# Two layers of a token transformer on one core: weighted values on four array positions, token norms in two passes

## The chip, the cores and the metric

The kernel runs on 1 core of one Trainium2 chip, as one launch. The metric is device time in microseconds (us) from start to end of the program. Before the change the median of 3 runs is 612.55 us (612.53 to 615.32).

## The reference, cut to what matters

64 clips of 7 tokens each (448 tokens, width 512) go through a patch embedding and two layers. Each layer is an attention with 16 heads of width 128 and a feed-forward part (FFN); the FFN's weights are quantised (ternary in layer 0, 4-bit in layer 1). What the change touches is the end of the token embedding, the first layer norm, and the product of attention weights and values:

```python
def layer_norm(x, gamma, beta, eps):
    mu = jnp.mean(x, axis=-1, keepdims=True)
    var = jnp.mean(jnp.square(x - mu), axis=-1, keepdims=True)
    return (x - mu) * jax.lax.rsqrt(var + eps) * gamma + beta
# token embedding
x = jnp.einsum('bpd,dh->bph', x, W) + b
h = layer_norm(x, g2, b2, EPS)
# attention of layer 0, on _layernorm(h)
attn = jax.nn.softmax(masked / jnp.sqrt(jnp.float32(d_head)), axis=-1)
z = jnp.einsum('biqp,biph->biqh', attn, v)
out = jnp.einsum('df,bqf->bqd', W_O, z_flat)
# attention of layer 1
out = jnp.einsum('bhqk,bhkd->bhqd', probs, v)
```

Attention is within a clip alone: position p of a clip sees the same clip's tokens.

## The kernel before, in words

**Layout.** The 448 tokens are four tiles (`TILES`) of 16 clips, 112 tokens each (`TT`). In tensors whose partitions are tokens of a tile ("slots"), a tile has 128 slots: four groups of 28 tokens (`GT`, four clips), each at a multiple of 32 (`GP`). The PSUM banks are `acc[0..3]`, in which all heads' outputs are summed, and `bq`, `bk`, `bv`, `bs`, the working banks (`bank` in the profile's rows; the profile leaves buffer numbers out).

**Engines.** There is no scheduler: each engine has its own program, written in order, and semaphores tie them together. `over_blocks` writes the first two heads out, loops over the middle ones in pairs, and writes the rest out. A wait stands in front of all that comes behind it on its engine.

**Attention on TensorE** (`head(n)`, n = 0 for layer 0 and 1 for layer 1; j is the head, s its parity, and work of head j-1 is placed inside head j):

1. in layer 1 and even heads, the rotary product for two heads (L1385)
2. queries into `bq` (L1367), wait for k_used, keys (L1373; in layer 1 one product, L1427)
3. wait for q_used, pt_ready, v_used, then `weigh_values` for head j-1 (L1322): one product for each tile, weights `vv` (128 slots x 128 of the head), moving `smT` (128 slots x 112 queries), into `bq`
4. values of head j into `bv` (layer 0: 16 products, L1379; layer 1: 4, L1439)
5. wait for k_used, scores (L1448): 16 products of 128 rows x 32 weight columns, 28 moving columns; in layer 1 and even heads also 32 rotary products (L1394) of 64 rows x 32 columns, on both row halves and two banks
6. `project` for head j-1: wait for z_used, four products (L1332) with moving `zT`, 448 columns.

The scores go to `bs` in layer 0, and to `bs` (even heads) or `bk` (odd) in layer 1.

**Attention on ScalarE** (L682 on): qT, kT, then zT of head j-1 out of `bq` in one copy (L687), vv (L689), and the exponential (L695). Behind the last head `last_z` copies zT in two halves of two tiles (L725), and `project_last` follows with one product for each tile (L1362).

**Softmax on VectorE** (`softmax`, L929 to L948). Its last instruction (L948) spreads the weights over a 128 x 112 block for each tile: `smQ` times `clip`, a mask that is 1 where slot and query are of the same group of 28 and the same clip. So `smT` is zero between slots and queries of different groups.

**The start.** `embed(t)` on TensorE (L1276) multiplies the normalised patches of tile t into `acc[t]`, and between its products stand the transposes of the next tile's patches. `embedded(t)` on VectorE adds the bias (L899), takes statistics, waits for GpSimd's power (`rstd`, L488), normalises (L865), multiplies by g2 (L904), adds b2 (L905), takes statistics again and writes -mean (`nmean`, L908). `norm_tokens(t)` on ScalarE turns -mean and rstd into a shift (L628) and writes xhat (L631). TensorE turns xhat into `acc[t]` (`turn_tile`, L1293), ScalarE copies it to xT (`turn1`, L642), and queries and values of head 0 for that tile follow (`by_tile`). Between statistics and normalisation `embedded(0)` and `embedded(1)` do other work of VectorE (`between`, patch_back); `embedded(2)` and `embedded(3)` have none.

## Time and profile before

| what | value |
|---|---|
| median of 3 runs | 612.55 us |
| profiled execution, its own time | 612.19 us |
| its span | 610.5 us |
| TensorE, matmuls busy | 591.4 us (97%) |
| TensorE, weight loads busy | 424.1 us |
| VectorE busy | 448.5 us (73%) |
| ScalarE busy | 275.9 us (45%) |
| GpSimd busy | 212.4 us (35%) |
| TensorE's clock granted, mean share | 0.997 |

The profile is that of one execution. PE is TensorE's matmuls, PEld its weight loads, DVE VectorE, ACT ScalarE, POOL GpSimd. A row of the timeline merges neighbouring instructions of one kind: start, how long the group lasts, engine, line, operation, result and operands, shape, count, and in brackets how long the engine had been idle ahead of it and what ended that.
### The profile page before, as it was taken

How to read it: one execution, taken by the hardware profiler on the slowest of the kernel's cores; microseconds unless marked ns; L12 is line 12 of the kernel's file. 1: busy time of each engine (PE TensorE's matmuls, PEld its weight loads, DVE VectorE, ACT ScalarE, POOL GpSimd, SP SyncE). 2: the span in 40 equal slices, each digit the busy share in tenths (PEclk: the TensorE clock that was granted, in tenths of full speed). 3: DMA queues.
4: the chain of work that ended last, by engine and by line, in shares of the span. 5: the costliest groups of instructions: out<-in, count | busy, mean ns of one | idle time of the engine just before them, and what ended most of it. 6: DMA issues, size and time to landing. Idle time of an engine off the chain costs nothing. (4 is left out here: it accounts for less than half of the span.)

```text
span 610.5 us, 11977 instructions
## 1 busy us (share of the span) xinstructions
PE 591.4 (97%) x4263; PEld 424.1 (69%) x4263; DVE 448.5 (73%) x853; ACT 275.9 (45%) x461; POOL 212.4 (35%) x176
## 2 busy tenths in 40 slices
PE   8998999999999999999999999999999999989996
PEld 4456677766677766668888887666666666558884
DVE  4886988788877677477655556678768778889985
ACT  2256344445544445464444324333333333567772
POOL 3220445554445544427644421000000000037994
PEclk9999999999999999999999999999999999999998
DMA  8931577555666554000320002253435334000001
GB/s 265 350 122 28 208 280 283 205 209 214 231 265 238 229 209 163 18 0 1 100 83 0 0 1 81 81 175 115 132 101 160 109 135 118 18 1 1 1 2 60
DMA packets 26268, 76.18 MB, mean 125 GB/s; under 512 B 7056, under 2 KB 7184, under 8 KB 26240
## 3 DMA queue, kind: packets, MB, share of 16 engines
q1 hardware_dynamic: 26240, 75.82, 36.3%
q8 instruction: 16, 0.26, 0.2%
q14 instruction: 12, 0.10, 0.1%
HBM read 74.79 MB, written 1.02 MB: 124 GB/s over the span
## 5 line engine op out<-in xcount | busy, mean ns | idle before, releaser
L1332 PE MATMUL acc<-zT,woring 128*128 128x448 f32 x240 | 98.2, 552 | 0.0
L488 POOL TENSOR_TENSOR rstd<-mv,half 112x1 f32<-112x1 f32 x32 | 17.6, 551 | 227.0 <-DVE mv L862 215.7
L1367 PE MATMUL bank<-xT,wring 128*128 128x384 f32 (+1 forms) x304 | 90.9, 441 | 0.6 <-ACT xT L642 0.6
L508 POOL TENSOR_TENSOR regB<-regB 128x1536 bf16<-128x1536 bf16 (+1 forms) x18 | 49.9, 2770 | 115.9 <-DVE regB L978 115.9
L1367 PEld LDWEIGHTS bank<-xT,wring 128*128 128x128 f32 x304 | 53.0, 190 | 34.6 <-issue 7.8
L1332 PEld LDWEIGHTS acc<-zT,woring 128*128 128x128 f32 x240 | 43.1, 189 | 34.6 <-issue 33.5
L1379 PE MATMUL bank<-wring,xT 128*128 128x128 f32 x512 | 60.5, 276 | 0.0
L1379 PEld LDWEIGHTS bank<-wring,xT 128*128 128x128 f32 x512 | 58.7, 192 | 0.0
L509 POOL TENSOR_TENSOR regA<-regB 128x1536 bf16 (+2 forms) x18 | 50.9, 2827 | 3.6 <-POOL regB L508 2.9
L929 DVE TENSOR_TENSOR smM<-bank,near 128x112 f32<-128x112 f32 x32 | 8.8, 274 | 54.7 <-PE bank L1448 33.3
L1373 PE MATMUL bank<-x_step,wring 128*128 128x384 f32 x128 | 43.9, 486 | 0.0
L1507 PE MATMUL bank<-xTlo,tring 128*128 128x448 f32 x120 | 43.9, 366 | 0.0
L1507 PE MATMUL bank<-xThi,tring 128*128 128x448 f32 x120 | 43.8, 365 | 0.0
L689 ACT ACTIVATE vv<-bank 128x512 f32<-128x512 f32 x32 | 19.1, 597 | 51.5 <-PE bank L1379 45.6
L1322 PEld LDWEIGHTS bank<-smT,vv 128*128 128x128 f32 x256 | 32.1, 191 | 13.4 <-ACT qT L682 10.1
L561 POOL TENSOR_TENSOR regB<-regB 128x448 f32<-128x448 f32 x32 | 36.0, 1158 | 0.0
L1373 PEld LDWEIGHTS bank<-x_step,wring 128*128 128x128 f32 x128 | 24.2, 190 | 16.7
L1322 PE MATMUL bank<-smT,vv 128*128 128x112 f32 x256 | 34.9, 279 | 0.8 <-ACT qT L682 0.5
L1631 PE MATMUL bank<-xThi,gu_w 128*128 128x448 f32 x86 | 33.0, 384 | 1.2 <-ACT regB L819 0.8
L682 ACT ACTIVATE qT<-bank 128x384 f32<-128x384 f32 x32 | 15.5, 485 | 38.9 <-PE bank L1367 38.9
L695 ACT ACTIVATE sm<-sm 128x28 f32<-128x28 f32 x32 | 7.2, 226 | 53.9 <-DVE sm L936 53.9
L1631 PE MATMUL bank<-xTlo,gu_w 128*128 128x448 f32 x86 | 31.4, 366 | 0.0
(194 smaller groups left out, 1223.8 us busy)
## 6 DMA issues: line engine op xcount, KB each, us to landing
wring<-wqkv SPq DMA_DIRECT2D x16, 768.0 KB, 4.9
regB<-wf SPq DMA_DIRECT2D x16, 768.0 KB, 6.4
wg<-wg SPq DMA_DIRECT2D x16, 768.0 KB, 8.0
regB<-words SPq DMA_DIRECT2D x128, 66.0 KB, 2.3
woring<-wo SPq DMA_DIRECT2D x32, 256.0 KB, 2.7
wring<-wq SPq DMA_DIRECT2D x16, 384.0 KB, 3.2
krT<-scales SPq DMA_DIRECT2D x16, 192.0 KB, 3.2
regB<-scales SPq DMA_DIRECT2D x16, 192.0 KB, 3.2
```

Source lines behind the costliest of these rows:

```text
L488: nc.gpsimd.tensor_tensor(rstd[:, t:t + 1], mv[:, t, 1:2], half[:, 0:1], ALU.pow).then_inc(rstd_ready, 1)
L508: link(nc.gpsimd.tensor_tensor(qr[:, cc], absw[s][:, cc], qd[:, cc], ALU.add))
L509: nc.gpsimd.tensor_tensor(wtern[:, bass.ds(j * 1536 + 512 * c, 512 * n)], qr[:, cc], sgnw[s][:, cc], ALU.mult).then_inc(tern_ready, n)
L561: nc.gpsimd.tensor_tensor(yT[:, o, :], yT[:, o, :], down[:, o, :], ALU.add).then_inc(y_added[o], 1)
L689: nc.scalar.activation(vv[s][:], bv[:, :].rearrange("p (t c) -> p t c", t=TILES), ACT.Copy).then_inc(a["v_used"], 1)
L1322: last = mm(b[:, tok(t)], vv[s][:, t, :], smT[:, t, :], start=True, stop=True)
L1332: last = mm(acc[o][:, 0:NT], woring[s][:, o * P:(o + 1) * P], zT[:], start=False, stop=at(j, HEADS - 2))
L1367: last = mm(packed(bq, tiles), w[:, k * P:(k + 1) * P], later((spread, dense)[n](xT[:, k, :], tiles)), start=(k == 0), stop=(k == KD - 1))
L1373: last = mm(bk[:, 0:NL], w[:, 512 + k * P:512 + (k + 1) * P], x_step[:, k, :], start=(k == 0), stop=(k == KD - 1))
L1379: last = mm(bv[:, t * DH:(t + 1) * DH], xT[:, k, slots(t)], w[:, 1024 + k * P:1024 + (k + 1) * P], start=(k == 0), stop=(k == KD - 1))
L1507: last = mm(bank[2 * s + c][:, 0:NT], tring[s][:, 512 * c + k * P:512 * c + (k + 1) * P], xs[:, k, :], start=(k == 0 and i == 0), stop=(k ...
L1631: last = mm(bank[r % 4][:, 0:NT], gu_w[:, g, c * F1 + j * P:c * F1 + (j + 1) * P], xs[:, g, :], start=(i == 0), stop=(i == 1))
```

## The change

`weigh_values` no longer multiplies a full 128 x 128 block for each tile. Groups 0 and 1 sit in slots 0 to 63 and groups 2 and 3 in slots 64 to 127, and between the two halves `smT` is zero. For each tile there are now four products of 64 slots x 64 columns of the head, with 56 moving queries: slot half h goes to its own bank (`bq` for h = 0, `bs` for h = 1; `bv` instead of `bs` and `bk` instead of `bq` for the last two tiles of the last head), column half c to its own 64 partitions. `smT` holds 56 columns a tile, with a mask `same` of 56 columns that GpSimd builds at the start in two copies. ScalarE copies zT in two instructions, the `bs` half first, and `last_z` has four. The scores that go to `bs` wait for the first of them. In layer 0 the values of tile 0 are moved ahead of the weighted values; in layer 1 one product of zeros with one column stands there.

`embedded` has two scalar_tensor_tensor passes, (x - mean) * g2 ahead of the wait for rstd and x * rstd + b2 behind it, in place of three. The last tile's xhat is written by VectorE, without nmean and ScalarE's two instructions. The counts of xhat_ready that others wait for are one lower accordingly.

```diff
@@ helpers
+        def z_bank(h, t, last_head):
+            return ((bk, bv) if last_head and t >= 2 else (bq, bs))[h]
...
@@ gpsimd, at the start
+            for h in range(2):
+                last = nc.gpsimd.tensor_copy(same[half_rows(h), :], clip[half_rows(h), h * HT:(h + 1) * HT])
+            last.then_inc(near_ready, 1)
+            pool.wait_ge(near_ready, 2)
@@ scalar, head
                     if not first(j):
                         act.wait_ge(a["pv_done"], j)
-                        nc.scalar.activation(zT[:], bq[:, 0:NT], ACT.Copy).then_inc(a["z_used"], 1)
+                        for h in (1, 0):
+                            nc.scalar.activation(zT_half(h, ALL_TILES), z_half(z_bank(h, 0, False), ALL_TILES),
+                                                 ACT.Copy).then_inc(a["z_used"], 1)
@@ scalar, last_z
-                for i, b in enumerate((bq, bk)):
-                    half_ = slice(i * 2 * TT, (i + 1) * 2 * TT)
+                for i in range(2):
+                    tiles = slice(2 * i, 2 * i + 2)
                     act.wait_ge(A[n]["pv_done"], HEADS + i)
-                    nc.scalar.activation(zT[:, half_], b[:, half_], ACT.Copy).then_inc(A[n]["z_used"], 1)
+                    for h in (1, 0):
+                        nc.scalar.activation(zT_half(h, tiles), z_half(z_bank(h, 2 * i, True), tiles),
+                                             ACT.Copy).then_inc(A[n]["z_used"], 1)
@@ scalar, tokens
             for t in range(TILES):
-                norm_tokens(t)
+                if t < TILES - 1:
+                    norm_tokens(t)
                 turn1(0, t)
@@ vector, embedded
                 r = stats(hid, t, EPS_TOK)
+                link(nc.vector.scalar_tensor_tensor(hid, hid, mv[:, t, 0:1], rows_b[0:TT, 1],
+                                                    ALU.subtract, ALU.mult))
                 between()
                 dve.wait_ge(rstd_ready, r)
-                link(normed(hid, hid, t))
-                link(nc.vector.tensor_tensor(hid, hid, rows_b[0:TT, 1], ALU.mult))
-                link(nc.vector.tensor_tensor(hid, hid, rows_b[0:TT, 2], ALU.add))
+                link(nc.vector.scalar_tensor_tensor(hid, hid, rstd[:, t:t + 1], rows_b[0:TT, 2],
+                                                    ALU.mult, ALU.add))
                 r = stats(hid, t, EPS_LN)
                 assert r == TILES + 2 * t + 2
+                if t == TILES - 1:
+                    dve.wait_ge(rstd_ready, r)
+                    normed(xhat[:, t, :], hid, t).then_inc(tok_last, 1)
+                    return
@@ vector, softmax
-                nc.vector.tensor_tensor(smT[:].rearrange("p t (g c) -> p t g c", c=GT),
-                                        smQ[:, :, 0:GT].unsqueeze(2).to_broadcast([P, TILES, GROUPS, GT]),
-                                        clip[:].rearrange("p (g c) -> p g c", c=GT).unsqueeze(1).to_broadcast(
-                                            [P, TILES, GROUPS, GT]), ALU.mult).then_inc(a["pt_ready"], 1)
+                nc.vector.tensor_tensor(smT[:, :, 0:HT].rearrange("p t (g c) -> p t g c", c=GT),
+                                        smQ[:, :, 0:GT].unsqueeze(2).to_broadcast([P, TILES, GROUPS // 2, GT]),
+                                        same[:].rearrange("p (g c) -> p g c", c=GT).unsqueeze(1).to_broadcast(
+                                            [P, TILES, GROUPS // 2, GT]), ALU.mult).then_inc(a["pt_ready"], 1)
@@ tensor, weigh_values
-                pe.wait_ge(A[n]["pt_ready"], j + 1)
-                pe.wait_ge(A[n]["v_used"], j + 1)
                 last_head = at(j, HEADS - 1)
                 for t in range(TILES):
-
-                    b = bk if last_head and t >= 2 else bq
-                    last = mm(b[:, tok(t)], vv[s][:, t, :], smT[:, t, :], start=True, stop=True)
+                    for h in range(2):
+                        b = z_bank(h, t, last_head)
+                        for c in range(2):
+                            last = mm(b[half_rows(c), t * HT:(t + 1) * HT],
+                                      vv[s][half_rows(h), t, half_rows(c)], smT[half_rows(h), t, 0:HT],
+                                      start=True, stop=True)
@@ tensor, head
                     if not first(j):
+                        pe.wait_ge(a["pt_ready"], j)
+                        pe.wait_ge(a["v_used"], j)
+                        if n == 0:
+                            values(w, 0)
+                        else:
+                            mm(bq[0:TT, 0:1], zeros[:, 0:TT], zeros[:, 0:1], start=True, stop=True)
                         weigh_values(n, j - 1, ps)
-                        pe.wait_ge(a["v_used"], j)
...
                     pe.wait_ge(a["k_used"], j + 1)
+                    if not first(j) and (n == 0 or s == 0):
+
+                        pe.wait_ge(a["z_used"], 2 * j - 1)
```

On TensorE, inside the loop of the first attention (L1373 keys, L1322 weighted values, L1379 values, L1448 scores; the names in brackets are the semaphores waited for), before:

```order
L1373 MATMUL bank<-x_step,wring 128x384 [waits k_used0]
L1373 MATMUL bank<-x_step,wring 128x384 x3
L1429 REGISTER_ALU
L1322 MATMUL bank<-smT,vv 128x112 [waits v_used0,pt_ready0,q_used0]
L1322 MATMUL bank<-smT,vv 128x112 x3
L1379 MATMUL bank<-wring,xT 128x128 [waits v_used0]
L1379 MATMUL bank<-wring,xT 128x128 x15
L1448 MATMUL bank<-kT,qT 32x28 [waits k_used0]
```

and with the change (there L1408, L1355, L1414 and L1493):

```order
L1408 MATMUL bank<-x_step,wring 128x384 [waits k_used0]
L1408 MATMUL bank<-x_step,wring 128x384 x3
L1464 REGISTER_ALU
L1414 MATMUL bank<-wring,xT 128x128 [waits v_used0,pt_ready0,q_used0]
L1414 MATMUL bank<-wring,xT 128x128 x3
L1355 MATMUL bank<-smT,vv 64x56 x16
L1414 MATMUL bank<-wring,xT 128x128 x12
L1490 REGISTER_ALU [waits k_used0]
L1493 MATMUL bank<-kT,qT 32x28 [waits z_used0]
```

Four of the sixteen products of values have moved ahead of the weighted values and carry their waits; the scores have a wait for z_used.

On TensorE in the second attention, an even head behind the loop (L1427 or L1462 keys, L1439 or L1481 values), before:

```order
L1427 MATMUL bank<-x_step,wring 128x384 [waits logit_ready1,k_used1]
L1322 MATMUL bank<-smT,vv 128x112 [waits v_used1,pt_ready1,q_used1]
L1322 MATMUL bank<-smT,vv 128x112 x3
L1439 MATMUL bank<-wring,latT 128x128 [waits rope_used,v_used1]
L1439 MATMUL bank<-wring,latT 128x128 x3
L1448 MATMUL bank<-kT,qT 32x28 [waits k_used1]
```

and with the change:

```order
L1462 MATMUL bank<-x_step,wring 128x384 [waits logit_ready1,k_used1]
L1471 MATMUL bank<-zeros 112x1 [waits v_used1,pt_ready1,q_used1]
L1355 MATMUL bank<-smT,vv 64x56 x16
L1481 MATMUL bank<-wring,latT 128x128 [waits rope_used]
L1481 MATMUL bank<-wring,latT 128x128 x3
L1493 MATMUL bank<-kT,qT 32x28 [waits z_used1,k_used1]
```

The product of zeros takes over the waits.

On VectorE, the last tile of the embedding, before:

```order
L899 TENSOR_TENSOR hidden<-acc,regB 112x512 [waits acc_done]
L860 BN_STATS st<-hidden 112x6 [waits dve_step]
L861 BN_AGGR mv<-st 112x2 [waits dve_step]
L862 TENSOR_SCALAR mv<-mv 112x1 [waits dve_step]
L865 TENSOR_SCALAR hidden<-hidden,mv,rstd 112x512 [waits rstd_ready]
L904 TENSOR_TENSOR hidden<-hidden,regB 112x512 [waits dve_step]
L905 TENSOR_TENSOR hidden<-hidden,regB 112x512 [waits dve_step]
L860 BN_STATS st<-hidden 112x6 [waits dve_step]
L861 BN_AGGR mv<-st 112x2 [waits dve_step]
L862 TENSOR_SCALAR mv<-mv 112x1 [waits dve_step]
L908 TENSOR_SCALAR nmean<-mv 112x1
L988 TENSOR_TENSOR x_step<-xT 128x1536 [waits xT_ready,near_ready]
```

and with the change:

```order
L926 TENSOR_TENSOR hidden<-acc,regB 112x512 [waits acc_done]
L887 BN_STATS st<-hidden 112x6 [waits dve_step]
L888 BN_AGGR mv<-st 112x2 [waits dve_step]
L889 TENSOR_SCALAR mv<-mv 112x1 [waits dve_step]
L928 SCALAR_TENSOR_TENSOR hidden<-hidden,mv,regB 112x512
L932 SCALAR_TENSOR_TENSOR hidden<-hidden,rstd,regB 112x512 [waits rstd_ready,dve_step]
L887 BN_STATS st<-hidden 112x6 [waits dve_step]
L888 BN_AGGR mv<-st 112x2 [waits dve_step]
L889 TENSOR_SCALAR mv<-mv 112x1 [waits dve_step]
L892 TENSOR_SCALAR xhat<-hidden,mv,rstd 112x512 [waits rstd_ready]
L1020 TENSOR_TENSOR x_step<-xT 128x1536 [waits xT_ready,near_ready]
```

One large pass stands ahead of the wait for rstd, and the engine itself writes xhat.

## Rows read from the trace of the kernel before

**Rows 1.** The page, busy time of TensorE's matmuls: us, share of the span, records.

```profile
PE 591.4 (97%) x4263; PEld 424.1 (69%) x4263; DVE 448.5 (73%) x853; ACT 275.9 (45%) x461; POOL 212.4 (35%) x176
```

**Rows 2.** Timeline of TensorE, first attention: start, us, engine, line, operation, count, idle before.

```profile
153.78 2.74 PE L1373 MATMUL bank<-x_step,wring 128*128 128x384 f32 x8
156.36 1.04 PE L1322 MATMUL bank<-smT,vv 128*128 128x112 f32 x8
157.24 3.75 PE L1379 MATMUL bank<-wring,xT 128*128 128x128 f32 x32
160.92 0.46 PE L1448 MATMUL bank<-kT,qT 128*32 128x28 f32 x32
161.30 2.90 PE L1332 MATMUL acc<-zT,woring 128*128 128x448 f32 x7
```

**Rows 3.** Timeline, second attention, an even head: weight loads (PEld) and matmuls (PE).

```profile
410.08 0.97 PEld L1322 LDWEIGHTS bank<-smT,vv 128*128 128x128 f32 x8 [0.55 <-ACT qT L682]
...
411.06 1.07 PE L1439 MATMUL bank<-wring,latT 128*128 128x128 f32 x8
...
412.06 0.46 PE L1448 MATMUL bank<-kT,qT 128*32 128x28 f32 x32
...
412.45 0.75 PE L1394 MATMUL bank<-krT,qrT 64*32 64x28 f32 x64
...
413.13 3.27 PE L1332 MATMUL acc<-zT,woring 128*128 128x448 f32 x8
```

**Rows 4.** Timeline of the start: TensorE's embedding, then the chain of tile 3.

```profile
9.88 3.66 PE L1276 MATMUL acc<-regA 128*112 128x512 f32 x8 [1.34 <-DMA regA<-w_tok]
...
29.06 12.18 PE L1276 MATMUL acc<-regA 128*112 128x512 f32 x28
...
41.80 0.68 DVE L899 TENSOR_TENSOR hidden<-acc,regB 112x512 f32<-112x512 f32 x1
...
43.69 0.55 POOL L488 TENSOR_TENSOR rstd<-mv,half 112x1 f32<-112x1 f32 x1 [1.24 <-DVE mv L862]
...
44.28 0.55 DVE L865 TENSOR_SCALAR hidden<-hidden,mv,rstd 112x512 f32<-112x512 f32 x1 [0.67 <-POOL rstd L488]
...
45.59 0.69 DVE L905 TENSOR_TENSOR hidden<-hidden,regB 112x512 f32<-112x512 f32 x1
...
47.49 0.55 POOL L488 TENSOR_TENSOR rstd<-mv,half 112x1 f32<-112x1 f32 x1 [3.25 <-DVE mv L862]
...
48.46 0.81 ACT L631 ACTIVATE xhat<-hidden,nmr,rstd 112x512 f32<-112x512 f32 x1
...
49.33 0.60 PE L1293 MATMUL acc<-ident,xhat 112*128 112x112 f32 x4 [1.39 <-ACT xhat L631]
```

**Rows 5.** Timeline of TensorE, end of layer 0's FFN: passes of one column.

```profile
347.16 0.73 PE L1545 MATMUL bank<-ones,krT 128*112 128x1 f32 x6
347.75 0.47 PE L1488 MATMUL acc<-tring,hhi 128*112 128x512 f32 x1
```

**Rows 6.** Windows, loads of L1448 (scores), then L1394 (rotary): stretch, us, busy (count).

```profile
412.00:412.13 0.13, 0.07 (x10) 1.00 0.00 0
...
412.00:412.28 0.28, 0.22 (x29) 1.00 0.00 0
...
412.40:412.47 0.07, 0.02 (x4) 1.00 0.00 0
...
412.40:412.56 0.16, 0.11 (x27) 1.00 0.00 0
...
412.40:413.00 0.60, 0.55 (x64) 1.00 0.00 0
```

**Rows 7.** Copies to zT by line: count, duration ns least/median/most, first and last start.

```profile
L687 ACT ACTIVATE zT<-bank x30: 544/544/545, 64.2 to 525.1; 128x448 f32<-128x448 f32 x30
...
L725 ACT ACTIVATE zT<-bank x4: 357/357/358, 259.3 to 532.2; 128x224 f32<-128x224 f32 x4
```

**Rows 8.** Groups by line and shape, VectorE: count, busy us, mean ns.

```profile
L1234 DVE SCALAR_TENSOR_TENSOR xhat<-bank,rstd,hidden 112x512 f32<-112x512 f32 x4 | 3.0, 743 | 0.0
```

More of the change, by code:

```diff
@@ L1437, in phase @@
                     for t in range(TILES):
+                        if n == 0 and t == 0:
+                            continue
                         if n == 1:
@@ L1462, in attention @@
                 heads_back(n, 1)
+                pe.wait_ge(A[n]["pt_ready"], HEADS)
+                pe.wait_ge(A[n]["v_used"], HEADS)
                 weigh_values(n, HEADS - 1, 1)
```

26 lines of the change are left out of this document (18 added, 8 removed).

## The prediction

> **What bounds the kernel now.** I read the page first, then the stretches that the change touches. TensorE is busy for 97% of the span [rows 1], so a pass that it no longer makes counts, but the busy share doesn't say what a pass costs; that has to be read from starts. A float32 product is recorded as two passes, each a weight load and a matmul, so "x8" is four products.
>
> In the first attention the groups of TensorE follow each other without a gap: weighted values (the four products that the change replaces) from 156.36 to 157.24, values to 160.92, scores to 161.30 [rows 2]. TensorE alone sets the pace there. In the second attention it does stand still once a head: the load of the weighted values had been idle for 0.55 us until ScalarE had copied qT [rows 3]. That wait lies ahead of the change and stays.
>
> At the start, between 41 and 54 us, TensorE turns one normalised tile after the other. It waits 1.39 us for the fourth tile, xhat(3) [rows 4], which hangs on a chain of VectorE, GpSimd and ScalarE work.
>
> **What a pass and a change of shape cost.** Weighted values: 8 passes of 128x128 weights and 112 columns in 0.88 us [rows 2], 0.110 each. The 32 passes of the values take 3.68 us [rows 2]: 32 x 0.112 and 0.10 more. The eight of the second attention take 1.00 [rows 3]: 8 x 0.112 and, again, 0.10. In both cases the scores follow, whose weights are 32 columns wide: going over from full weights to a narrower shape costs 0.10. Behind an idle stretch the same 8 passes take 0.98 [rows 3] instead of 0.88, so a first load that nothing hides costs 0.10. A pass that moves a single column still takes 0.59/6 = 0.098 [rows 5]: the load sets the price, some 0.11 for 128 weight columns, and the moving columns hide behind it.
>
> The scores (32 passes on four column positions) take 0.39 until the rotary scores begin [rows 3]. Their loads start at 19 per 0.15 us [rows 6], 7.9 ns each, or 31.6 ns for one round over four positions, just above a quarter of the full load's 0.11. So 32 passes are 0.25 us, and the other 0.14 is the way out, to the next shape.
>
> **Part 1, weighted values as 64x64.** Four full products (8 passes) become 16 products (32 passes) on four positions: two row halves, two column halves. A round is one pass on each position, there are 8 rounds, and a round costs a 64-column load: half of 0.110 is 0.055, twice the scores' 31.6 ns is 0.063; I take 0.059, so 0.47 for eight. This needs the two row halves to load at the same time. The scores don't show that, the rotary scores do: they run on two row halves and four column positions, and 23 of their loads start within 0.09 us [rows 6], 3.9 ns each, twice the rate of one row half. Later 37 loads need 0.44 us, 12 ns each; I need no more than one in 14.7 ns (0.059/4).
>
> To the 0.47 come the way in, 0.10, the way out, 0.14, and an exposed first load of the full passes behind, 0.09 (0.10 less the part that the way out holds): 0.80 against 0.88 to 0.89. Every saving by the smaller array is nearly eaten by two more changes of shape. **First attention: 0.09 for each of 15 heads, -1.3.** The tile of values that is moved ahead of them costs nothing: same passes, and their wait for v_used stood behind the weighted values before.
>
> In the second attention nothing is moved ahead; a bfloat16 product of one column stands there. It starts behind the idle stretch, so it pays the exposed load, 0.10, and then the way in, 0.10, with nothing to overlap. So 0.20 + 0.47 + 0.14 + 0.09 = 0.90 against 0.98. **Second attention: 0.08 for each of 15 heads, -1.2.**
>
> **Part 2, what hangs on the two banks.** ScalarE copies zT in two instructions of 224 columns, 0.36 each [rows 7], instead of one of 0.54: 0.18 more for a head. In the first attention the scores now wait for the first copy, but twelve products of values, 2.7 us, stand between. In the second, in even heads alone, 0.90 us of values stand between, while pv_done, the hop to ScalarE and one copy need about 0.2 + 0.05 + 0.36 = 0.6. The projection waits for both copies, about 1.0, with values and scores (1.3) between. All hidden; the cover that is thinnest is 0.3 us in even heads. VectorE's last product of the softmax halves to 224 columns, some 0.2 us less, but pt_ready came long before it was needed: nothing. The last head of each attention has no such cover: its products save 0.09, but the first projection waits for two copies of 112 columns instead of one of 224: by the two rows 0.27 each against 0.36, and as much as 0.15 more. **+0.1 for both together.**
>
> **Part 3, token norms.** VectorE begins tile 3 at 41.80, when it is through with tile 2, while embed(3) ends at about 41.24 [rows 4]. Each tile loses one pass: three of 0.55, 0.69 and 0.69 behind the wait for rstd become one ahead of the wait and one behind it, of 0.74 each by the nearest row of that kind [rows 8]. Tiles 0 to 2 together are over 2 us shorter, so tile 3 starts when embed(3) is done, near 41.3: 0.5 earlier. Within it: the power on GpSimd starts 1.89 after the first pass, as before (41.80 to 43.69), at 43.2; the new first pass hides behind it and the second ends at 44.5. From the end of the last pass to the second power it is 1.2 us (46.28 to 47.49), so that power ends at 46.25, and VectorE then normalises itself, 0.55, where before there were the hop to ScalarE, nmr and 0.81 of xhat. xhat(3) is there at 46.9 instead of 49.27. TensorE can't use all of it: it was busy until 49.33 - 1.39 = 47.94. **-1.4**, all of the idle time. Tiles 1 and 2 don't get earlier: their copies alternate on ScalarE behind the turn of tile 0. The x_step pass of VectorE and the qT copy follow the last turn and shift with it. Two more small copies stand ahead of GpSimd's first power, but the first product of the embedding waits 1.34 us for the token weights [rows 4], which covers them. Nothing.
>
> **Sum:** -1.3 - 1.2 + 0.1 - 1.4 = -3.8. The profiled execution took 612.19 us, so 608.4; the median of the three runs is 612.55, 0.36 more. Forecast 608.7 for a median.
>
> **Bounds.** The round of four is not in the trace. Lowest: loads that start as in the first stretch of the rotary scores, 0.053 a round, with an exposed load of 64 instead of 128 columns: 0.09 less for a head, 2.8 us, hence 606. Highest within this case: each change of shape 0.03 dearer because rows change too, 2 us, hence 610.7.
>
> **The rivals.**
>
> Rival 1, the shape brings nothing: ScalarE's two copies or the dearer changes of shape take the 2.4 us back (0.1 for a head decides it) and only the start is saved: 611 to 613. For it: thin cover in even heads, and an estimate that is a difference of two near numbers. Against: covers counted above.
>
> Rival 2, slower: the two row halves don't load side by side. Then there are 16 rounds, 0.94 instead of 0.47, and each of 32 heads loses 0.47: 608.7 + 15 = 623.7. It decides above 0.55 us for the rounds, where the gain in attention is gone. Against it stand the 23 loads in 0.09 us; for it, that over the whole group 64 passes still need 0.68 us [rows 3], which is no more than twice the scores' price.
>
> Rival 3, slower: load and move of one row half exclude each other. Moving costs 0.047 for 56 columns (a pass of 384 columns takes 2.58/8 = 0.322, from 153.78 to 156.36 [rows 2]); 8 x (0.055 + 0.047) = 0.82 instead of 0.47, so 11 us more: 620. The scores speak against it, with 31.6 ns a round for a load of 27 (a quarter of 0.11) and a move of 23 (28 columns). By the Trainium skill (TensorE: Matmul & The Clock Gate, Part 3, The mechanism) a weight load overlaps matmuls in flight only where its row group differs; by that rule it would be this rival, since two positions here share each row half, and the sum would be 620 instead of 608.7. The trace disagrees for the full array and for the scores, so I give it little.
>
> **How the numbers follow.** A change below 0.5% (3.1 us) is about what a measurement can't tell from none: 609.5 to 615.6. Forecast case 0.75, of which 0.52 fall below 609.5 (its centre is 0.8 below the edge) and 0.23 above; rival 1 0.11, same; rival 2 0.07, rival 3 0.04, others that are slower 0.03. So faster 0.52, same 0.34, slower 0.14. The range takes the forecast's bounds and rival 1 and leaves rivals 2 and 3 out: 605.9 to 613.5.
>
> **What would show it.** From the first pass of the 64x64 group to the next full group 0.70 us (0.47 + 0.14 + 0.09), with four starts per 0.059; over 1.1 us is rival 2 or 3: loads in pairs, or loads that start only when moves end. In the first attention, moved values, 64x64 group and the three other tiles together 4.48 instead of 4.56. In the second the idle time ahead of the one-column product stays 0.55. The idle time ahead of the fourth turn is gone, and TensorE turns it near 47.9; if it still waits, part 3 failed. If the scores wait for ScalarE's zT, rival 1 is at work.

## The result, and the profile after

| | before, run beside it | after | ratio (95% interval) |
|---|---|---|---|
| the changed kernel | 613.93 us (4 runs) | 607.75 us (606.38 to 609.34) | 0.9903 (0.9881 to 0.9925) |
| the same once more | 612.51 us (26 runs) | 606.72 us (605.73 to 608.02) | 0.9914 (0.9885 to 0.9942) |

The forecast was 608.7 us within 605.9 to 613.5. The change took 5.3 to 6.0 us off by the ratios (5.8 to 6.2 by the medians) where 3.8 were forecast. One of the 26 runs took 1202.5 us at a full clock; it is left out of the ratio, and without it the median is 612.44. The changed kernel's profiled execution took 609.34 us, with a span of 607.6 and a granted clock of 0.997.

The page gives TensorE 5046 matmul records instead of 4263 and 589.4 us of busy time instead of 591.4 [rows 1]; that row doesn't show where 5 us went:

```profile
PE 589.4 (97%) x5046; PEld 417.8 (69%) x5046; DVE 435.2 (72%) x849; ACT 276.7 (46%) x493; POOL 213.8 (35%) x178
```

**First attention.** The timeline of TensorE, same head as [rows 2] (start, length, engine, line, what, count):

```profile
154.72 1.05 PE L1414 MATMUL bank<-wring,xT 128*128 128x128 f32 x8
155.70 0.69 PE L1355 MATMUL bank<-smT,vv 64*64 64x56 f32 x32
156.32 2.94 PE L1414 MATMUL bank<-wring,xT 128*128 128x128 f32 x24
159.20 0.46 PE L1493 MATMUL bank<-kT,qT 128*32 128x28 f32 x32
```

Read from start to start: the 64x64 group takes 0.62 us; the values ahead of it and behind it 0.98 and 2.88, where the 24 passes behind cost 24 x 0.112 and 0.19. From 154.72 to 159.20 it is 4.48, where [rows 2] had 4.56. The gain of 0.08 is what is left of a group that is 0.26 shorter.

**Second attention**, a head with rotary scores, all engines' rows that matter (PEld is the weight loads):

```profile
408.16 0.81 PE L1462 MATMUL bank<-x_step,wring 128*128 128x384 f32 x2
...
408.36 0.49 ACT L704 ACTIVATE qT<-bank 128x384 f32<-128x384 f32 x1 [2.09 <-PE bank L1402]
408.90 0.13 PEld L1471 LDWEIGHTS bank<-zeros 128*112 128x112 bf16 x1 [0.55 <-ACT qT L704]
...
409.04 0.69 PE L1355 MATMUL bank<-smT,vv 64*64 64x56 f32 x32
...
409.66 1.16 PE L1481 MATMUL bank<-wring,latT 128*128 128x128 f32 x8
409.80 0.60 ACT L710 ACTIVATE zT<-bank 128x224 f32<-128x224 f32 x2 [0.30 <-PE bank L1355]
...
410.75 0.45 PE L1493 MATMUL bank<-kT,qT 128*32 128x28 f32 x32
```

(Lines that aren't needed are left out at "...".) The 0.55 stands, as forecast. From the end of that idle time (408.90) to the scores (410.75) it is 1.85; in [rows 3] it was 1.98 (410.08 to 412.06). ScalarE begins the two copies of zT at 409.80, 0.14 behind TensorE's first pass of the values, and has both at 410.40, before the scores begin.

Two places are not like that head. In the first period of the second attention, ahead of the first weighted values, TensorE waits for VectorE's `smT` and not for qT. Before the change:

```profile
377.14 0.62 DVE L948 TENSOR_TENSOR smT<-smQ,clip 128x448 f32<-128x448 f32 x1
...
377.83 0.97 PEld L1322 LDWEIGHTS bank<-smT,vv 128*128 128x128 f32 x8 [0.87 <-ACT qT L682]
```

and after:

```profile
376.50 0.39 DVE L980 TENSOR_TENSOR smT<-smQ,same 128x224 f32<-128x224 f32 x1
...
376.96 0.13 PEld L1471 LDWEIGHTS bank<-zeros 128*112 128x112 bf16 x1 [0.63 <-ACT qT L704]
```

Both loads start 0.07 behind the end of VectorE's product (377.76 and 376.89); the profile names qT, whose copy had ended 0.37 and 0.12 before the load. That product is now 0.23 shorter, and so is this one period, on top of what the group gives. Behind the last head of the first attention, TensorE now waits for ScalarE's copies:

```profile
257.44 1.11 PE L1397 MATMUL acc<-woring,zT 128*112 128x512 f32 x2 [0.30 <-ACT zT L750]
```

Before, it went on from the weighted values to this projection without idle time.

**The start.** The timeline of VectorE, GpSimd and TensorE for tile 3, against [rows 4]:

```profile
43.60 0.74 DVE L928 SCALAR_TENSOR_TENSOR hidden<-hidden,mv,regB 112x512 f32<-112x512 f32 x1
43.76 0.99 POOL L510 TENSOR_TENSOR rstd<-mv,half 112x1 f32<-112x1 f32 x1 [1.93 <-DVE mv L889]
44.85 0.75 DVE L932 SCALAR_TENSOR_TENSOR hidden<-hidden,rstd,regB 112x512 f32<-112x512 f32 x1 [0.51 <-POOL rstd L510]
...
47.40 0.55 DVE L892 TENSOR_SCALAR xhat<-hidden,mv,rstd 112x512 f32<-112x512 f32 x1 [0.66 <-POOL rstd L510]
...
48.35 0.55 PE L1327 MATMUL acc<-ident,xhat 112*128 112x112 f32 x4
```

The new passes take 0.74 and 0.75, as estimated from [rows 8]. The power on GpSimd takes 0.99 where it took 0.55 [rows 4], and VectorE waits 0.51 for it. TensorE turns the fourth tile without idle time ahead of it; xhat(3) has been there since 47.95, so 0.4 us of slack are left.

**Stretch by stretch.** Starts read from the timelines of six profiled executions, in us. "Turns" is from the first tile's turn to the fourth's, "to scores" from there to the first scores, "middle" from the 16th head's scores to the first scores of the second attention (last heads and the first FFN), "rest" from the last scores to the start of the last matmul:

| | turns | to scores | attention 1 | middle | attention 2 | rest |
|---|---|---|---|---|---|---|
| before | 8.25 | 8.09 | 195.99 | 119.61 | 152.84 | 78.56 |
| changed | 6.69 | 8.04 | 194.74 | 121.27 | 150.85 | 78.50 |
| changed, again | 6.70 | 8.04 | 194.66 | 119.67 | 150.80 | 78.62 |
| products alone | 8.72 | 9.73 | 194.67 | 119.67 | 150.79 | 79.34 |
| norms alone | 6.70 | 8.04 | 195.98 | 119.61 | 152.83 | 79.27 |
| no product of zeros | 6.70 | 8.04 | 194.58 | 121.28 | 152.19 | 79.24 |

What the change did itself is in columns 1, 3 and 5: 1.6, 1.3 and 2.0 us, 4.9 in all. The middle is 0.06 longer where no low clock falls into it. The table leaves out what lies ahead of the first turn: it comes at 41.08 in the kernel before and between 39.18 and 42.02 in the ten executions with the new norms, with other waits on the way (the one near 20 us is 0.71 to 1.98 us long), so the whole spans of two executions can differ by as much without the change. The entries 9.73, 121.27 and 121.28 are 1.6 to 1.7 above their neighbours, and 79.2 to 79.3 is 0.7 above. They are another thing: a granted clock of 0.50 for 3.4 us. The windows of the changed kernel where it happens in the middle stretch (from, to and length; then busy time and number of instructions of PE, PEld, DVE, ACT and POOL; then the granted clock and two numbers on DMA):

```profile
262.00:264.00 2.00, 1.12 (x8) 0.70 (x8) 1.32 (x7) 1.62 (x3) 1.10 (x2) 1.00 0.00 0
264.00:266.00 2.00, 1.66 (x12) 1.31 (x13) 1.98 (x4) 1.71 (x5) 0.00 (x0) 0.98 0.00 0
266.00:268.00 2.00, 2.00 (x11) 2.00 (x11) 2.00 (x5) 1.99 (x4) 0.00 (x0) 0.50 0.00 0
```

TensorE had been busy for 1.12 and 1.66 of two stretches of 2 us, at a clock of 1.00; its idle times there are 0.69 and 0.50 us, the same in every execution. Then it works without a gap at 0.50, which is 1.2 GHz. The work around it is the same in the second execution, where the clock stayed at 1.00.

### The profile page after: what moved, and what is told of

Read it like the earlier page. It is cut to its first block and busy times, and to the rows that moved or that the text cites. A ratio compares the mean times of both kernels' runs of the same rounds, so it can differ in the third digit from the quotient of the medians.

```text
span 607.6 us, 13607 instructions
## 1 busy us (share of the span) xinstructions
PE 589.4 (97%) x5046; PEld 417.8 (69%) x5046; DVE 435.2 (72%) x849; ACT 276.7 (46%) x493; POOL 213.8 (35%) x178
## 5 line engine op out<-in xcount | busy, mean ns | idle before, releaser
L510 POOL TENSOR_TENSOR rstd<-mv,half 112x1 f32<-112x1 f32 x32 | 19.3, 604 | 222.7 <-DVE mv L889 211.5
L1414 PE MATMUL bank<-wring,xT 128*128 128x128 f32 x512 | 64.4, 278 | 0.4 <-ACT qT L704 0.4
L1414 PEld LDWEIGHTS bank<-wring,xT 128*128 128x128 f32 x512 | 60.9, 192 | 5.6 <-ACT qT L704 1.0
L1408 PE MATMUL bank<-x_step,wring 128*128 128x384 f32 x128 | 43.9, 486 | 0.0
L1408 PEld LDWEIGHTS bank<-x_step,wring 128*128 128x128 f32 x128 | 24.2, 190 | 16.7
L1231 DVE SCALAR_TENSOR_TENSOR regB<-bank,sc_f,regB 128x448 f32<-128x448 f32 x44 | 27.6, 678 | 4.1 <-PE bank L1678 2.2
L706 ACT ACTIVATE kT<-bank 128x384 f32<-128x384 f32 x32 | 15.7, 492 | 31.1 <-PE bank L1408 27.1
```

The costliest lines, as they stand in the source:

```text
L510: nc.gpsimd.tensor_tensor(rstd[:, t:t + 1], mv[:, t, 1:2], half[:, 0:1], ALU.pow).then_inc(rstd_ready, 1)
L1231: nc.vector.scalar_tensor_tensor(b if r >= 6 else part_sum, b, scale_of(j, c * KD + g), part_sum, ALU.mult, ALU.add).then_inc(dve_took, 1)
L1408: last = mm(bk[:, 0:NL], w[:, 512 + k * P:512 + (k + 1) * P], x_step[:, k, :], start=(k == 0), stop=(k == KD - 1))
L1414: last = mm(bv[:, t * DH:(t + 1) * DH], xT[:, k, slots(t)], w[:, 1024 + k * P:1024 + (k + 1) * P], start=(k == 0), stop=(k == KD - 1))
```

## Experiments

**1. The changed kernel again, and each of its two parts alone.** "Products alone" has the new `weigh_values` and the old token norms; "norms alone" the reverse.

```diff
@@ products alone: vector, embedded (and xhat of the last tile by ScalarE, the counts of xhat_ready as before)
-                link(nc.vector.scalar_tensor_tensor(hid, hid, mv[:, t, 0:1], rows_b[0:TT, 1], ...))
                 between()
                 dve.wait_ge(rstd_ready, r)
-                link(nc.vector.scalar_tensor_tensor(hid, hid, rstd[:, t:t + 1], rows_b[0:TT, 2], ...))
+                link(normed(hid, hid, t))
+                link(nc.vector.tensor_tensor(hid, hid, rows_b[0:TT, 1], ALU.mult))
+                link(nc.vector.tensor_tensor(hid, hid, rows_b[0:TT, 2], ALU.add))
```

> The changed kernel as it is, for a narrower interval. Theory A (the two traces compared without the stretch in which the clock was halved): 1.0 us from the start, 1.3 from the first attention, 2.0 from the second, so 4.3 below the kernel before, ratio 0.993. Theory B (something beyond the parts that were changed, such as a halved clock behind the last head of layer 0 that falls on one kernel more often than on the other): the ratio stays near 0.990 and executions of both kernels fall into groups some 1.5 to 3 us apart.

> The 64x64 products with the old token norms (three passes, xhat of the last tile by ScalarE). Theory A: 3.3 us below the kernel before, ratio 0.9946; the first attention 0.08 a head shorter and the second 0.13, TensorE again idle 1.4 us before the turn of tile 3. Rival (the gain of the median comes from the start): ratio 0.998 or above.

> The new token norms with the old weighted values. Theory A: 1.0 to 1.4 us below the kernel before, ratio 0.998; the idle time before the fourth turn gone, both attentions as before to 0.02 us a head. Rival (the start is worth more than the trace shows): ratio 0.995 or below.

Measured against 612.51 us: again 606.72, 0.9914; products alone 608.64, 0.9946 (0.9923 to 0.9968), -3.3 us; norms alone 609.79, 0.9964 (0.9947 to 0.998), -2.2 us. They add up to -5.5 by the ratios, the whole gave -5.3 and -6.0, with intervals of 1 us and more on each. The traces are sharper: each stretch of the changed kernel is, to 0.1 us, that of the part alone that touches it, if the low clock is set aside, so the two parts don't touch each other. By the table the products take 3.2 to 3.4 us out of the two attentions, and the norms 1.6 to 2.0 out of the turns. The repeat of the changed kernel does not decide between its two theories: 0.9914 lies between 0.993 and 0.990, and its interval holds both. The products alone came at the 0.9946 that was expected, but with 1.87 us of idle time and not 1.4; the norms alone came between their theory (0.998) and its rival (0.995), with the idle time gone and both attentions unchanged.

The profiled execution of products alone shows what the wait ahead of the fourth turn can do besides. Its timeline, and the windows around it:

```profile
49.92 0.60 PE L1319 MATMUL acc<-ident,xhat 112*128 112x112 f32 x4 [1.87 <-ACT xhat L653]
```

```profile
50.00:52.00 2.00, 2.00 (x15) 2.00 (x16) 0.79 (x1) 1.44 (x2) 0.00 (x0) 0.76 0.00 0
52.00:54.00 2.00, 2.00 (x11) 2.00 (x11) 2.00 (x2) 2.00 (x3) 0.00 (x0) 0.50 0.00 0
```

TensorE is idle for 1.87 us, and behind it the clock is 0.50 for 3.4 us: that is the 9.73 in the table instead of 8.04. Of the three traces with the old norms two show it there (this one and experiment 4's, with 1.87 and 1.86 us of idle time; the kernel before, with 1.39, does not), of the ten with the new norms none. Over all executions, the mean granted clock was 0.996 or less in 36 of 60 of the kernel before, in 15 of 24 of the other two kernels with the old norms, and in 23 of 70 of those with the new; the means are 0.9961, 0.9959 and 0.9974. Of the kernel before, the seven executions at 0.992 took 614.4 us in the mean and the six at 1.000 took 611.1, so a difference of 0.0013 is worth some 0.5 us by estimate. It is a rough measure: part of the low clock falls behind the last matmul, where it costs nothing (in the trace of the kernel before all of it does, from 607.2 on). That the idle time calls the lower clock is the reading that fits; the runs show the two together and don't prove it.

**2. Is the way in worth a product of zeros?** In both layers the waits sit on an instruction of TensorE that only adds to a semaphore; no full product is issued ahead of the group.

```diff
@@ tensor, head
-                        if n == 0:
-                            values(w, 0)
-                        else:
-                            mm(bq[0:TT, 0:1], zeros[:, 0:TT], zeros[:, 0:1], start=True, stop=True)
+                        pe.sem_inc(lead_sem, 1)
                         weigh_values(n, j - 1, ps)
...
                     for t in range(TILES):
-                        if n == 0 and t == 0:
-                            continue
```

> The changed kernel without a full-shape product between the waits and the 64x64 group: in layer 1 the product of one column is gone, in layer 0 tile 0 of values stands behind the group again; an instruction of TensorE's queue carries the waits. Theory A (the way in costs 0.10 only behind full-shape work that is still running; behind the idle wait for qT it costs nothing): layer 1 saves 0.14 a head, 2.1 us in all, layer 0 the same to 0.03 a head; ratio to before 0.990. Rival (the full product hides something, a start of the queue or the first loads of the halves): no gain or a loss in layer 1, ratio 0.993 or above.

Measured: 609.02 us, 0.9939 (0.9914 to 0.9963). No gain; that it is slower than the changed kernel is not clear, as the intervals overlap and these executions had the lower mean clock (0.9964 against 0.9985). In the first attention the period of a head is 13.14 instead of 13.13, so tile 0 of the values ahead of the group gains nothing worth naming. The timeline of TensorE in the second attention:

```profile
408.76 0.81 PE L1463 MATMUL bank<-x_step,wring 128*128 128x384 f32 x2
409.59 0.69 PE L1356 MATMUL bank<-smT,vv 64*64 64x56 f32 x32
410.21 1.16 PE L1477 MATMUL bank<-wring,latT 128*128 128x128 f32 x8
411.30 0.45 PE L1489 MATMUL bank<-kT,qT 128*32 128x28 f32 x32
```

From the key product (x_step) to the scores it is 2.54 instead of 2.59: the product of zeros costs 0.05 us, not the 0.14 between its start and the group's (408.90 to 409.04). The group starts 0.83 behind the key product here, and the zeros started 0.74 behind it: the other 0.09 fits a first load that is exposed whatever comes first. Fifteen times 0.05 would be 0.7 us. Its trace shows 1.4 us more for the second attention instead, by two holes within the rotary scores, of which the changed kernel's trace has none:

```profile
391.55 0.32 PE L1430 MATMUL bank<-krT,qrT 64*32 64x28 f32 x23 [1.08 <-issue]
```

No operation that the trace shows releases them ("issue"). They take 1.08 and 0.92 us and are in heads 2 and 14 (of 0 to 15), the first and the last even head with a group of weighted values; why they come with this edit stays open.

**3. The order of the row halves, and a group twice.** In the first kernel all products of row half 0 stand ahead of all of row half 1; in the second the group is issued twice in each of 30 heads.

```diff
@@ row halves in turn: tensor, weigh_values
-                for t in range(TILES):
-                    for h in range(2):
+                    for h in range(2):
+                        for t in tiles:
@@ twice: tensor, head
+                        for t in range(TILES):
+                            ... the sixteen products once more ...
                         weigh_values(n, j - 1, ps)
```

> The changed kernel with the same sixteen products for a head in another order: all of row half 0 first, then all of row half 1, so that neighbouring products alternate between two positions, not four. Theory (a round of four costs one 64-column load, 58.4 ns, because the four positions load side by side): the same 32 passes now go in 16 rounds of two, 0.93 us instead of 0.47, so +0.47 for each of 32 heads, 606.7 + 15 = about 622 us, and starts come every 29 ns. Rival (a start costs 14.6 ns whatever its position): nothing changes, 606.7 us. A middle case, where loads of the other row half are taken ahead of their turn, lies between and shows an uneven grid of starts.

> The changed kernel with the 64x64 group issued twice in each of the 30 heads of the loops (the second writes the same values again). Theory: the second group pays its eight rounds alone, 8 x 58.4 ns = 0.47 us, and no change of shape, so 30 x 0.47 = 14.0 us more: about 620.7 us. If the changes of shape were cheap and the rounds dear (the group's 0.62 us from its first start to the next full group all rounds), it would be 30 x 0.62 = 18.6 us more: 625.3 us.

Measured against 612.9 us: in turn 614.83, 1.003 (1.0008 to 1.0052), 8.1 us above the changed kernel's 606.72 (the kernel before, run beside them, was 0.4 higher than beside the first series); twice 620.43, 1.0115 (1.0086 to 1.0145), 13.7 above it where 14.0 were expected. First attention, row halves in turn:

```profile
155.54 0.96 PE L1352 MATMUL bank<-smT,vv 64*64 64x56 f32 x32
156.43 2.94 PE L1417 MATMUL bank<-wring,xT 128*128 128x128 f32 x24
```

and with the group twice (L1475, then L1355):

```profile
158.77 0.69 PE L1475 MATMUL bank<-smT,vv 64*64 64x56 f32 x32
159.28 0.65 PE L1355 MATMUL bank<-smT,vv 64*64 64x56 f32 x32
159.86 2.39 PE L1414 MATMUL bank<-wring,xT 128*128 128x128 f32 x19
```

A second group adds 159.86 - 158.77 - 0.62 = 0.47 us: eight rounds of 0.058, and the first group's other 0.15 is the change of shape, paid once. In turn, the group takes 0.89, 0.27 more, and the periods of nearly all heads grow by 0.25 to 0.28; 0.27 x 30 is the 8.1 us, and the two attentions of its trace are 8.0 us longer. The expected 0.47 would have needed 16 rounds; 0.89 - 0.15 is 12.7 of them. In the list of single starts two passes start every 0.058 us (0.10 between the first two rounds) until 0.29 us after the first; then four start in three of the next four rounds; then two again. A position takes a new pass every 0.058 us, so four in a round must be of both row halves. By the trace the first pass of row half 1 starts before the last three rounds of row half 0 (the trace doesn't name positions; this is read from the spacing). So neither "a start costs 14.6 ns wherever it is" nor "strictly in order" holds: products of the other row half begin ahead of their turn, but only some, which is the middle case that was named.

**4. Two column positions alone.** The kernel before, each product cut in two column halves: 128x64 weights, 112 moving columns, one bank.

```diff
@@ tensor, weigh_values
-                    last = mm(b[:, tok(t)], vv[s][:, t, :], smT[:, t, :], start=True, stop=True)
+                    for c in range(2):
+                        half_ = slice(c * 64, (c + 1) * 64)
+                        last = mm(b[half_, tok(t)], vv[s][:, t, half_], smT[:, t, :], start=True, stop=True)
```

> The kernel before with each weighted-values product cut in two column halves (128x64 weights, 112 moving columns, two positions, one bank), nothing else changed: 16 passes in eight rounds of two. Theory (load and move of different passes overlap, the longer of the two sets a round): moving 112 columns takes 0.322/384 x 112 = 0.094 us against a load of 0.055 to 0.058, so a group is 8 x 0.094 = 0.75 and some 0.33 for the changes of shape, 1.08 instead of 0.88: +0.2 for a head, 6 us over the kernel before, near 618 us. Rival (the load alone sets a round, 0.058): 0.47 + 0.33 = 0.80, -0.1 for a head, near 609.5 us. Second rival (load and move of a position exclude each other): 8 x 0.15 = 1.2 and 0.33, +0.65 for a head, near 633 us.

Measured: 617.19 us, 1.0063 (1.0044 to 1.0082), 4.3 above the kernel before. First attention:

```profile
160.15 0.99 PE L1324 MATMUL bank<-smT,vv 128*64 128x112 f32 x16
161.07 3.84 PE L1381 MATMUL bank<-wring,xT 128*128 128x128 f32 x32
164.84 0.46 PE L1450 MATMUL bank<-kT,qT 128*32 128x28 f32 x32
```

The group takes 0.92: eight rounds of 0.096 (the single starts) and 0.15. A move of 112 columns was estimated at 0.094, so the move sets the round and the load of the next pass hides behind it; the two add up nowhere. In the first attention the period of a head grows by 0.23, close to the 0.2 expected: 0.13 in the group and the values behind it (4.69 instead of 4.56), and 0.09 on the way in, as the keys ahead take 2.67 (157.48 to 160.15) instead of 2.58. In the second the period grows by 0.02 to 0.03 alone, where the way in lies behind the idle stretch. The forecast of 6 us for this kernel came to 3.3 in the two attentions of the trace, with 3.2 us more by two stretches at the lower clock. What makes the change pay is the 56 columns of two row halves, not the narrower weights.

**5. Filling the idle 0.55 us.** Values of the second attention issued ahead of the wait for qT, in the seven heads in which their bank is free.

```diff
@@ tensor, head
+                    early = 2 if n == 1 and s == 0 and not first(j) else 0
+                    if early:
+                        pe.wait_ge(rope_used, u + 1)
+                        for t in range(early):
+                            mm(bv[:, t * DH:(t + 1) * DH], latT[:, slots(t)], w[:, 640:768], start=True, stop=True)
                     pe.wait_ge(a["q_used"], j + 1)
...
-                    for t in range(TILES):
+                    for t in range(early, TILES):
```

> The changed kernel with two of the four tiles of values issued ahead of the wait for qT in the even heads of the second attention (seven of them), where TensorE stood idle for 0.55 us. Theory: two tiles are 0.45 us of full passes that fill the idle time, so it falls to about 0.1; but only 0.45 us of values are then left between the 64x64 group and the scores, less than the 0.6 us that pv_done, the hop and ScalarE's first copy of zT need, so the scores start to wait 0.15 to 0.2 us. Net 0.25 to 0.3 for a head, 7 heads: about 2 us less, 604.8 us. Rival 1 (the wait for zT takes all of it back): 606.7 us. Rival 2 (the first copy comes in time): -3.1 us, 603.6 us.

Measured: 606.18 us, 0.9888 (0.9863 to 0.9913). In the trace:

```profile
405.00 0.81 PE L1462 MATMUL bank<-x_step,wring 128*128 128x384 f32 x2
405.65 0.61 PE L1468 MATMUL bank<-wring,latT 128*128 128x128 f32 x4
...
406.19 0.69 PE L1355 MATMUL bank<-smT,vv 64*64 64x56 f32 x32
406.81 0.71 PE L1487 MATMUL bank<-wring,latT 128*128 128x128 f32 x4
407.45 0.46 PE L1499 MATMUL bank<-kT,qT 128*32 128x28 f32 x32
```

The idle time is gone, and the gain is 0.15 us for a head (11.10 instead of 11.25 from its predecessor's scores), 1.0 us in all. The early values start at 405.65, 0.65 behind the key product's start, and in the changed kernel the product of zeros stood 0.74 behind it (408.90 and 408.16). So of the "0.55 idle" of the loads 0.09 was time in which TensorE did nothing: the rest was covered by two passes that moved 384 columns each. Two more runs asked whether the wait for zT hid a further gain: one tile early, and one tile early with a second in the place of the zeros.

```diff
@@ one tile early
-                    early = 2 if n == 1 and s == 0 and not first(j) else 0
+                    early = 1 if n == 1 and s == 0 and not first(j) else 0
@@ and without zeros
+                        elif s == 0:
+                            mm(bv[:, DH:2 * DH], latT[:, slots(1)], w[:, 640:768], start=True, stop=True)
```

> The changed kernel with one of the four tiles of values issued ahead of the wait for qT in the even heads of the second attention (seven of them); the run with two tiles took 2.45 us from the key product to the scores of such a head, the changed kernel 2.59. Theory: most of the 0.55 us of idle loads was no lost time, because the two passes of x_step ahead of it still move their 384 columns (0.65 us from their start, and the next pass stood 0.74 behind that start), so there is only some 0.09 us of true gap and 0.1 us of an exposed first load to be had, whatever the number of tiles; with one tile the 0.09 us that the scores then waited for zT go away too: 2.36 us, 0.23 for a head, 7 heads, -1.6 us against the changed kernel. Rival (the 0.55 us is lost time and a tile fills 0.22 of it, and the scores waited for something else with two tiles): the gap shrinks by a tile's 0.22 and the first load stays exposed, 2.45 us or more, no better than with two tiles, -1.0 us or less.

> As the run with one tile early, and in those seven heads the product of zeros goes too: the second tile of values stands in its place, behind the wait, and carries it. Theory: the product of zeros costs 0.10 us where it stands behind full passes (0.14 and 0.21 from its start to the group's in the two kinds of head), while the scores wait about 0.09 us for zT because only two tiles are left behind the group: the two cancel, 2.35 us from key product to scores, -1.6 us against the changed kernel. Rival (the zeros cost nothing, as the run without them in 15 heads suggests, 0.02 for a head): then only the wait for zT is added, 2.45 us, -1.0 us.

Measured against 611.85 us: 606.36, 0.9918 (0.9899 to 0.9938), and 605.9, 0.9917 (0.989 to 0.9943). The last one's trace:

```profile
405.55 0.81 PE L1462 MATMUL bank<-x_step,wring 128*128 128x384 f32 x2
...
407.99 0.46 PE L1501 MATMUL bank<-kT,qT 128*32 128x28 f32 x32
```

All three take 2.44 to 2.45 from the key product to the scores, where the changed kernel takes 2.59. The scores never waited for zT, not even with two tiles behind the group (0.64 = 4 x 0.112 and the usual 0.19). So the wait for zT that all three forecasts counted on is not there. The rivals of the last two named the 2.45 us that came, but for reasons that don't hold: 0.55 us of lost time in the one, a wait for zT in the other. What is saved is the 0.09 of true gap and 0.04 to 0.05 of the way in (0.10 from the zeros to the group with one tile early, where it was 0.14 behind the wait); a tile ahead of the group costs the 0.22 that it saves behind it, and the product of zeros nothing once full passes stand ahead of it. The versions are 1.0 us better than the changed kernel in the trace; their times don't tell them from it.

**6. The slower power on GpSimd.** For tiles 2 and 3 the first pass stands behind the wait for rstd.

```diff
@@ vector, embedded
+                if t < 2:
                     link(nc.vector.scalar_tensor_tensor(hid, hid, mv[:, t, 0:1], rows_b[0:TT, 1], ...))
                 dve.wait_ge(rstd_ready, r)
+                if t >= 2:
+                    link(nc.vector.scalar_tensor_tensor(hid, hid, mv[:, t, 0:1], rows_b[0:TT, 1], ...))
```

> The changed kernel with the first of the two token-norm passes of tiles 2 and 3 moved behind the wait for rstd, so that VectorE stands still while GpSimd takes the power. Theory (the power runs slower because VectorE's pass runs beside it, 0.99 against 0.55 us): the power of these tiles goes back to 0.55 us, VectorE waits about 0.8 instead of 0.51 and both passes of 0.75 follow: 0.3 us later for each of the two tiles, the fourth turn 0.3 to 0.6 us later behind the third, start of the first scores 0.3 to 0.6 later, about 607 us. Rival (the power took 0.99 for a reason of its own): it still takes 0.99, VectorE waits 1.25, and each tile ends 0.75 later, up to 1.5 us in all, about 608 us.

Measured: 608.02 us, 0.9934 (0.9911 to 0.9956). The timeline of VectorE and GpSimd:

```profile
42.62 0.55 POOL L510 TENSOR_TENSOR rstd<-mv,half 112x1 f32<-112x1 f32 x1 [2.10 <-DVE mv L889]
43.20 0.75 DVE L934 SCALAR_TENSOR_TENSOR hidden<-hidden,mv,regB 112x512 f32<-112x512 f32 x1 [0.66 <-POOL rstd L510]
```

The power is back at 0.55: the pass beside it had made it 0.44 slower. The same execution holds the counter-case. Tiles 0 and 1 keep their pass ahead of the wait, and their powers take 0.99:

```profile
31.05 0.99 POOL L510 TENSOR_TENSOR rstd<-mv,half 112x1 f32<-112x1 f32 x1 [1.24 <-DVE mv L889]
```

It is not any pass of VectorE that does it. In the changed kernel's trace the bias addition, 0.68 us with one operand in a PSUM bank, ran from 36.33 to 37.01, and the power that started at 36.43 beside it took 0.55. VectorE waits 0.66 for it and then runs both passes, so xhat(3) comes some 0.28 later, but the start does not: turns 6.69 and to scores 8.05, as in the changed kernel, since the slack of 0.4 takes it. That the fourth turn would be 0.3 to 0.6 later was wrong. The time came at the rival's 608 us, and the trace speaks against the rival: the 1.3 us above the changed kernel's 606.72 is not in this part; its profiled execution has the lower clock for 3.4 us in the middle stretch, 1.6 us.

## Why the prediction came out as it did

- **The round of four, 0.059 us by estimate.** 0.058, shown by the doubled group. Four starts per 0.058, and 0.47 for eight rounds: right.
- **First attention, 0.09 a head.** 0.08 in the steady heads (13.21 to 13.13), and 1.3 us in the stretch: right. The point "first pass of the group to the next full group 0.70" was put wrongly: it is 0.62, since the exposed load of 0.09 lies behind the next group's first start; the whole, 4.48, is as forecast.
- **Second attention, 0.08 a head, -1.2.** This step missed in size: 0.13 and 0.11 in the steady heads (11.38 to 11.25, 9.48 to 9.37), 0.38 in the first period (6.80 to 6.42), 2.0 us in all. For the steady heads, the forecast added 0.10 for an exposed load to 0.10 for the way in, and from the zeros' start to the group's it is 0.14 for both; experiment 2 shows that the two overlap, as taking the zeros away gives back 0.05 only. For the first period, the forecast put VectorE's shorter product at nothing, since `smT` "came long before it was needed". That holds for the other 31 groups; ahead of this one `smT` ended 0.07 before the load, and 0.23 of the 0.38 come from it. "TensorE stands still there for 0.55" was wrong too: 0.09 of it was, by experiment 5.
- **Two banks.** ScalarE's copies take 0.356 and 0.268 each ([rows 7] had given 0.36 and 0.27). Inside the loops nobody waits for them: right, and the thin cover in the heads with rotary scores holds even with half of the values. Behind each last head the first projection waits 0.30 us for the copies, as was feared. What the products save pays for most of it, and 0.04 to 0.06 for each is left, about the +0.1 forecast for both.
- **Token norms, -1.4.** The fourth turn lost its idle time, as forecast, and 1.6 us came out of the turns. The 0.2 between them is a reading: the idle 1.39 is counted from the modelled end of the group ahead, which overlaps the next group when there is no wait. One step of the chain missed: the power's 0.55 became 0.99. Counted from the first turn, as the whole execution ran 0.58 later, VectorE began tile 3 at 0.20 where 0.22 was forecast, and xhat(3) came at 6.29 where it was 5.8. TensorE was busy until 6.69, so the error cost nothing; that was luck, as nothing in the forecast had looked at what VectorE's pass does to GpSimd.
- **Rivals.** Rival 1 has no case: no wait for zT inside the loops, and the changes of shape cost what was estimated or less. Rival 2, loads one after the other, would give 0.94 for the rounds and didn't happen; with the products ordered by row half it comes true in part, +0.27 a head. Rival 3, load and move exclusive within a row half, would have given 0.82 for the rounds where 0.47 was measured, and experiment 4, whose two positions share all rows, has rounds that cost the move alone. By the Trainium skill (TensorE: Matmul & The Clock Gate, Part 3, The mechanism) a load overlaps matmuls in flight only where its row group differs. The rounds of 0.058 and 0.096 us don't agree with that: on these products the measurements decide against it.
- **What was not in the sum.** 4.9 us by the stretches, and 5.3 to 6.0 in the times. Two things may hold the rest. The turns took 8.25 us in the one trace of the kernel before and 8.72 in both other traces with the old norms, 0.47 more. And about 0.5 us, by the mean granted clock, goes with fewer stretches at the lower clock under the new norms. The intervals (some 1.5 us each way) don't resolve more.

## To carry to other kernels

A smaller array shape saves load time, but every change of shape cost 0.10 us in and 0.15 out here, plus a first load that nothing hides, so a group of 0.88 us gained 0.08; look for longer groups, or for places where the change lies behind a wait, which gave half as much again. Read the idle time of weight loads against the moves that run beside it before counting it as lost. Order products that go to different row halves alternately.

## What the runs showed that had not been expected

- GpSimd's power on 112 single elements took 0.55 us alone and beside an addition with one operand in PSUM, and 0.99 while VectorE ran a scalar_tensor_tensor pass of 512 columns with its operands in SBUF (experiment 6).
- One of the 32 groups had another wait that ended last: the weighted values hung on VectorE's `smT` in the first period of the second attention, and gained 0.23 us from its halved product.
- Products of the second row half start ahead of their turn, for three of eight rounds; the order written costs 0.27 us a head (experiment 3).
- The clock fell to 0.50 for 3.4 us behind stretches with idle times of TensorE (0.69 and 0.50 us, or 1.87), in some executions of a kernel and not in others; at the fourth turn it went with an idle time of 1.87 us and cost 1.7 us.
- Two holes of 1.08 and 0.92 us without a visible releaser within the rotary scores, with the semaphore instruction in the place of the leading product (experiment 2). Their cause is open.
